# Down projections in pairs behind every second step, two convolutions moved inside images, products summed in twos

**Profiler page.** How to read it: one execution, slowest core, us unless ns; L and a number is a source line. 1 busy time by engine, 2 the same in 40 slices (tenths; PEclk the granted TensorE clock), 3 DMA queues, 4 the chain that set the end, 5 groups by cost and what they waited for, 6 DMA issues and landing times.

```text
span 485.8 us, 7865 instructions; the slowest of 8 cores (483.8 to 485.8 us)
## 1 busy us (share of the span) xinstructions
PE 397.2 (82%) x2128; PEld 180.6 (37%) x2128; DVE 297.2 (61%) x375; ACT 207.4 (43%) x295; POOL 217.2 (45%) x233
## 2 busy tenths in 40 slices
PE   0000003899999999999999999999999999999995
PEld 0000003794343333653333346533333433333331
DVE  2677777834765578457547753565477556555556
ACT  1000000445668655454745544446445454544542
POOL 6000600000106752975656368316563783666662
PEclk9999999999999999999999999999999999999999
DMA  8999999550045566038460904260606048051600
GB/s 235 312 326 320 325 323 315 121 133 2 1 101 142 107 144 147 3 92 189 96 141 10 211 6 109 50 150 0 146 8 149 1 114 191 5 117 34 149 18 17
DMA packets 11465, 61.44 MB, mean 126 GB/s; under 512 B 1568, under 2 KB 4128, under 8 KB 9248
## 3 DMA queue, kind: packets, MB, share of 16 engines
q1 hardware_dynamic: 10992, 59.01, 46.4%
q10 hardware_dynamic: 432, 1.94, 1.8%
HBM read 54.93 MB, written 3.61 MB: 121 GB/s over the span
## 4 chain that ended last, share of the span: by engine, by line
PE 79%; DMA 14%; DVE 4%; issue 1%; ACT 0%; SPq 0%; DVEq 0%; ACTq 0%
PE slot L1228 45%; PE ye L1234 24%; DMA amring<-in_x 14%; PE slot L1080 8%; DVE amall L795 3%; PE slot L1147 1%; PE slot L1158 1%; DVE amall L826 1%; PE slot L1168 1%; DVE acc L1029 0%; PE slot L1136 0%; ACT q_own L682 0%; PE slot L1130 0%; ACT s L733 0%; DVE qtmp L857 0%
## 5 line engine op out<-in xcount | busy, mean ns | idle before, releaser
L1228 PE MATMUL slot<-tok,mstage 64*128 64x392 f32 x1152 | 229.8, 516 | 0.0
L994 DVE SCALAR_TENSOR_TENSOR h<-slot,packed,s 128x784 f32<-128x784 f32 x144 | 148.9, 1034 | 129.3 <-ACT s L733 123.2
L733 ACT ACTIVATE s<-slot,packed 128x784 f32<-128x784 f32 x144 | 131.7, 914 | 140.3 <-PE slot L1228 137.7
L1228 PEld LDWEIGHTS slot<-tok,mstage 64*128 64x128 f32 x1152 | 98.7, 186 | 120.5 <-issue 85.2
L1234 PE MATMUL ye<-h,w_sb 128*64 128x392 f32 x572 | 125.5, 517 | 0.0
L571 POOL TENSOR_TENSOR pprod<-yes,amring 128x392 f32<-128x392 f32 x62 | 63.5, 1025 | 64.1 <-ACT yes L743 60.4
L586 POOL TENSOR_TENSOR acc<-acc,prod 128x392 f32<-128x392 f32 x62 | 63.0, 1016 | 27.5 <-DVE prod L1021 14.0
L586 POOL TENSOR_TENSOR acc<-acc,pprod 128x392 f32<-128x392 f32 x62 | 63.4, 1022 | 13.0 <-DVE prod L1018 6.8
L795 DVE TENSOR_REDUCE amall<-amring 128x1 f32<-128x1568 f32 x28 | 50.0, 1786 | 19.0 <-DMA amring<-in_x 18.7
L1234 PEld LDWEIGHTS ye<-h,w_sb 128*64 128x64 f32 x572 | 28.4, 134 | 79.6 <-issue 79.6
L743 ACT ACTIVATE yes<-ye,packed 128x392 f32<-128x392 f32 x82 | 47.6, 580 | 0.0
(11 more groups left out here) (109 smaller groups left out, 192.9 us busy)
## 6 DMA issues: line engine op xcount, KB each, us to landing
amring<-gates_d SPq DMA_DIRECT2D x32, 784.0 KB, 9.6
amring<-in_x SPq DMA_DIRECT2D x29, 784.0 KB, 8.1
out<-acc SPq DMA_DIRECT2D x16, 196.0 KB, 9.3
xin<-in_x SPq DMA_DIRECT2D x3, 784.0 KB, 7.8
q_oth<-q_own SPq DMA_DIRECT2D x6, 391.5 KB, 10.8
amring<-in_x SPq DMA_DIRECT2D x3, 392.0 KB, 7.8
mstage<-in_w ACTq DMA_DIRECT2D x1, 1152.0 KB, 8.7
packed<-in_consts ACTq DMA_DIRECT2D x1, 456.0 KB, 8.4
```

Source lines behind the costliest of these rows:

```text
L733: act.activation(s_sb[kk % 2][:], g_slot(kk)[:, :, 0:TN], ACT.Silu, bias=b13_sb[:, expert_of(k), 0:1]).then_inc(s_done, 1)
L994: dve.scalar_tensor_tensor(h_sb[kk % H_RING][:], u_slot(kk)[:, :, 0:TN], b13_sb[:, expert_of(k), 1:2], s_sb[kk % 2][:], ALU.add, ALU.mult) ...
L1228: return pe.matmul(out[:, a, 0:TN], mstage[rows, expert_of(k), w], tok[p % 2][rows, t * TN:(t + 1) * TN], start=True, stop=True)
```

**Old kernel.**

| what | before |
| --- | --- |
| time, median of 3 runs | 485.39 us |
| the profiled execution: its own time | 487.45 us |
| its span on the slowest core | 485.8 us |
| TensorE matmuls (PE) busy | 397.2 us, 82% |
| VectorE (DVE) busy | 297.2 us, 61% |
| ScalarE (ACT) busy | 207.4 us, 43% |
| GpSimd (POOL) busy | 217.2 us, 45% |
| chain that ended last | PE 79%, DMA 14%, DVE 4% |
| gate and up products (L1228) | 1152 instructions, 229.8 us busy |
| down projections (L1234) | 572 instructions, 125.5 us busy |
| convolutions (L1080) in the chain | 8% |

**Task.**

```python
def _L0_conv_ref(x, weight, bias):
    dqx, dqw = _fake_quant(x, weight)   # amax of |x| over batch, height, width
    out = lax.conv_general_dilated(dqx, dqw, window_strides=STRIDE, padding=PADDING, ...)
    return out + bias[None, :, None, None]

def _forward(x, gn_scale, gn_bias, Wg, w1, b1, w3, b3, w2, b2, sw1, sb1, sw3, sb3, sw2, sb2):
    xn = group_norm(x, gn_scale, gn_bias)
    t = jnp.transpose(xn, (0, 2, 3, 1)).reshape(-1, C)
    probs = jax.nn.softmax(t @ Wg, axis=-1)
    topw, topi = jax.lax.top_k(probs, TOP_K)              # 2 of 8 experts
    topw = topw / jnp.sum(topw, axis=-1, keepdims=True)
    gates = jnp.zeros((T, E), t.dtype).at[jnp.arange(T)[:, None], topi].set(topw)
    g = jnp.einsum('tc,eci->tei', t, w1) + b1[None]
    u = jnp.einsum('tc,eci->tei', t, w3) + b3[None]
    h = jax.nn.silu(g) * u
    ye = jnp.einsum('tei,eic->tec', h, w2) + b2[None]
    routed = jnp.einsum('tec,te->tc', ye, gates)
    shared = jax.nn.silu(t @ sw1 + sb1) * (t @ sw3 + sb3) @ sw2 + sb2
    return x + moe_out                                    # moe_out = routed + shared
```

**Patch.**

- The down projection of a step no longer stands behind each step: after every odd step TensorE makes two, those of the step two back and of the step before. ScalarE's evictions follow the same order.
- The convolutions of images 2 and 3 move from between the images to steps 30 and 60, that is within images 0 and 1, and the statistics, norm and routing that follow from them move too.
- The small matmuls of norm and routing now stand between the gate and the up products of their step, and all write one of the two down banks in place of a slot.
- In images 1 to 3 VectorE adds its products up in twos, so GpSimd makes six additions a tile where it made eight.
- Image 0's gated products start at step 17 in place of 14. Gate and up products count a semaphore for each half.

```diff
@@ -56,23 +56,26 @@
-MEAN_AT = [-2, 12, of(1, 2), of(2, 2)]
-VAR_AT = [-1, 13, of(1, 4), of(2, 4)]
-RSTD_AT = [-1, 13, of(1, 5), of(2, 5)]
-XN_AT = [(), (17, 19), of(1, 8, 10), of(2, 8, 10)]
-ROUTE_AT = [0, 21, of(1, 14), of(2, 14)]
-LOGITS_AT = [1, 22, of(1, 15), of(2, 15)]
-TOP_AT = [(0, 0, 1, 1, 2, 2, 3, 3, 4, 4, 5, 5), (23, 24, 25, 26, 26, 27, 27, 28, 29, 29, 30, 31),
-          of(1, 16, 16, 18, 18, 20, 20, 22, 22, 24, 24, 26, 26), of(2, 16, 16, 18, 18, 20, 20, 22, 22, 24, 24, 26, 26)]
-TANH_AT = [4, 29, of(1, 23), of(2, 23)]
-GATES_AT = [6, 31, of(1, 28), of(2, 28)]
-VALUES_AT = [6, 27, of(1, 24), of(2, 24)]
-ROWS_AT = [10, 35, of(1, 33), of(2, 33)]
-QUANT_AT = [(), (), (11, 12), of(1, 6, 12)]
-ROUND_AT = [(), (), (13, 15), of(1, 12, 18)]
-STATS_AT = 6, 7, 8, 9
-SHARED_AT = 7, 8, 9, 10
-FIRST_MIX = 14
+CONV_AT = {2: 30, 3: of(1, 24)}
+STATS_AT = [(), (7, 7, 8, 9), (31, 32, 33, 34), of(1, 26, 28, 30, 32)]
+MEAN_AT = [-2, 12, 36, of(1, 34)]
+VAR_AT = [-1, 14, of(1, 2), of(2, 0)]
+RSTD_AT = [-1, 13, 36, of(1, 35)]
+XN_AT = [(), (17, 19), of(1, 6, 8), of(2, 4, 6)]
+ROUTE_AT = [0, 22, of(1, 12), of(2, 10)]
+LOGITS_AT = [2, 24, of(1, 14), of(2, 12)]
+TOP_AT = [(1, 1, 2, 2, 3, 3, 4, 4, 5, 5, 6, 6), (24, 25, 27) + 9 * (29,),
+          of(1, 14, 14, 16, 16, 18, 18, 20, 20, 22, 22, 24, 24), of(2, 12, 12, 14, 14, 16, 16, 18, 18, 20, 20, 22, 22)]
+TANH_AT = [5, -1, of(1, 21), of(2, 19)]
+GATES_AT = [7, 29, of(1, 26), of(2, 24)]
+VALUES_AT = [7, 29, of(1, 25), of(2, 23)]
+ROWS_AT = [10, 32, of(1, 30), of(2, 28)]
+QUANT_AT = [(), (), (10, 11), of(1, 6, 8)]
+ROUND_AT = [(), (), (12, 14), of(1, 10, 12)]
+SHARED_AT = 8, 10, 11, 12
+FIRST_MIX = 17
+
+TANH_BEHIND = 2
 XH = 2
 SHIFTS = 4
@@ -132,7 +135,7 @@
     if p == 0 and k < TILES:
         return SHARED_AT[k]
     if p == 0:
-        return max(k + LAG + 1, FIRST_MIX + (k - TILES) * 7 // 8)
+        return max(k + LAG + 1, FIRST_MIX + (k - TILES) * 3 // 4)
     return of(p, k) + LAG + (1 if on_pool(p, k) else 0)
@@ -150,8 +153,26 @@
     return (POOL_MIXES if on_pool(p, k) else V_MIXES).index((p, k)) + 1
+def in_pair(p, k):
+
+    return p > 0 and k >= TILES and not on_pool(p, k) and not in_tail(p, k)
+
+
+def second(p, k):
+    return in_pair(p, k) and expert_of(k) % 4 == 0
+
+
+PAIRS = [m for m in MIXES if second(*m)]
+SUMS = [m for m in MIXES if m[1] >= TILES and (not in_pair(*m) or second(*m))]
+
+
+def pair_at(p, k):
+    return mix_at(p, k) + 1
+
+
 def added(p, k):
-    return E * TILES * p + k - TILES + 1
+
+    return SUMS.index((p, k if (p, k) in SUMS else k + 2)) + 1
 def routed(p, k):
@@ -291,8 +312,7 @@
         def aux(n, what):
-            at = AUX_AT[n, what]
-            return u_slot(at)[:, 1, :] if at >= 0 else ye[1]
+            return ye[1]
         def down_bank(kk):
...
@@ -604,7 +624,7 @@
                 at = now
                 if on_pool(p, k):
                     gate(p, k)
-                if not in_tail(p, k):
+                if (p, k) in SUMS and not in_tail(p, k):
                     add(p, k)
         @block.scalar
...
@@ -745,13 +765,16 @@
                                ).then_inc(ye_read, 1)
             for p in range(N_IMG):
-                if p and p + 1 < N_IMG:
-
-                    act.wait_ge(mixed_v, mix_count(p - 1, TILES - 1))
-                    for t in range(TILES):
-                        evac(p + 1, (p + 1) % 2, t)
                 for k in range(STEPS):
                     kk = of(p, k)
+                    for n in range(2, N_IMG):
+                        if kk == CONV_AT[n]:
+
+                            act.wait_ge(mixed_v, mix_count(n - 2, TILES - 1))
+                            for t in range(TILES):
+                                evac(n, n % 2, t)
+                                if n == 2 and t == TANH_BEHIND:
+                                    tanh(1)
                     for n in range(N_IMG):
                         if kk == MEAN_AT[n]:
                             group_mean(n)
@@ -764,10 +787,10 @@
                         if kk == ROWS_AT[n]:
                             gate_rows(n)
                     silu(p, k)
-                    if kk > LAG:
-                        q, m = divmod(kk - LAG - 1, STEPS)
-                        if not direct(q, m):
-                            expert_out(q, m)
+                    if kk % 2:
+                        for done in (kk - LAG, kk - 1):
+                            if done >= 0 and not direct(*divmod(done, STEPS)):
+                                expert_out(*divmod(done, STEPS))
                     for n in range(N_IMG):
                         if kk == TANH_AT[n]:
                             tanh(n)
...
@@ -1028,12 +1051,21 @@
                 dve.wait_ge(acc_done, added(p, k) - 1)
                 dve.tensor_tensor(sums[:], sums[:], product(p, k)[:], ALU.add).then_inc(acc_done, 1)
-            def statistics(n):
-
-                for t in range(TILES):
-                    stats(n, n % 2, t)
-                dve.wait_ge(st_done, TILES * (n + 1))
-                aggregate(n)
+            def pair(p, k):
+
+                other = product(p, k - 2)
+                dve.wait_ge(mixed_v, mix_count(p, k))
+                dve.tensor_tensor(product(p, k)[:], product(p, k)[:], other[:], ALU.add).then_inc(paired, 1)
+
+            def statistics(kk):
+
+                for n in range(N_IMG):
+                    for t in range(len(STATS_AT[n])):
+                        if STATS_AT[n][t] == kk:
+                            stats(n, n % 2, t)
+                    if kk in STATS_AT[n][-1:]:
+                        dve.wait_ge(st_done, TILES * (n + 1))
+                        aggregate(n)
             def mixes(kk):
...
@@ -1120,8 +1149,7 @@
             def aux_free(n, what):
                 pe.wait_ge(aux_read, aux_use(n, what))
-                if AUX_AT[n, what] > 0:
-                    pe.wait_ge(s_done, AUX_AT[n, what])
+                wait_bank(pe, AUX_AT[n, what] - 3)
             def group_mean(n):
                 aux_free(n, "mean")
@@ -1235,40 +1263,51 @@
                                     h_sb[kk % H_RING][:, a, :], start=True, stop=True)
                 ins.then_inc(y_done, 1)
-            def gate_products(kk, conv_before):
-
-                if kk % STEPS < 2 and conv_before:
-
-                    pe.wait_ge(conv_read, TILES * (kk // STEPS + 1) + (TILES if kk % STEPS else 2))
+            def conv_left(kk, tiles):
+
+                for n, at in [(1, 0), *CONV_AT.items()]:
+                    if at == kk:
+                        pe.wait_ge(conv_read, TILES * n + tiles)
+
+            def gate_products(kk):
+
+                if kk == 0:
+                    pe.wait_ge(xn_first, len(XN_ON_V))
+                    pe.wait_ge(xn_done, xn_parts(0))
+                conv_left(kk, 2)
+                conv_left(kk - 1, TILES)
                 if kk > 1:
                     pe.wait_ge(h_done, kk - 1)
-                up(g_slot(kk), kk, GATE, 0)
-                up(g_slot(kk), kk, GATE, 1).then_inc(g_done, 1)
-
-            def up_products(kk, conv_before):
-
-                if kk % STEPS == 0 and conv_before:
-                    pe.wait_ge(conv_read, TILES * (kk // STEPS + 1) + 3)
+                for a in range(2):
+                    up(g_slot(kk), kk, GATE, a).then_inc(g_done, 1)
+
+            def up_products(kk):
+
+                conv_left(kk, 3)
                 if kk:
                     pe.wait_ge(s_done, kk)
-                if kk in AUX_AT.values():
-                    pe.wait_ge(aux_read, aux_up_to(kk))
-                up(u_slot(kk), kk, UP, 0)
-                up(u_slot(kk), kk, UP, 1).then_inc(u_done, 1)
+                for a in range(2):
+                    up(u_slot(kk), kk, UP, a).then_inc(u_done, 1)
             def down_projection(kk):
                 if kk >= 0:
                     wait_bank(pe, kk - 2)
+                    if kk % 2:
+
+                        pe.wait_ge(aux_read, aux_up_to(kk + 2))
                     pe.wait_ge(h_done, kk + 1)
                     whole_down(kk)
             for p in range(N_IMG):
-                conv_before = p + 1 < N_IMG
                 for k in range(STEPS):
                     kk = of(p, k)
+                    for n in range(2, N_IMG):
+                        if kk == CONV_AT[n]:
+                            conv(n)
+                    gate_products(kk)
                     for n in range(N_IMG):
                         if kk == MEAN_AT[n]:
                             group_mean(n)
@@ -1280,15 +1319,11 @@
                             logits(n)
                         if kk == ROWS_AT[n]:
                             gate_rows(n)
-                    gate_products(kk, conv_before)
-                    up_products(kk, conv_before)
-                    down_projection(kk - LAG)
-                if p + 2 < N_IMG:
-                    conv(p + 2)
-
-            wait_bank(pe, ALL_STEPS - 4)
-            pe.wait_ge(h_done, ALL_STEPS - 1)
```

(38 more changed lines are left out.)

**Predicted.** TensorE was taken to bound the kernel from the expert steps to the end. 485.4 us less 16 for pairs plus 3 for small products and their bank gave 472.4; it predicted 472.5 us, range 467 to 480.

**Outcome.** Run time went up by 0.7%.

The kernel became slower: 488.75 us (median of 4 runs, 488.60 to 488.87) against 485.35 us before (4 runs, 485.22 to 485.41), ratio 1.007, 95% interval 1.0053 to 1.0088. The forecast was 472.5 us.

A forecast was written before the change was run, and what follows sets the result against it.

The forecast's parts named there:

- TensorE sets the time: From the start of the expert steps to the end, TensorE's rows follow without idle time; 79% of the span is on it.
- two steps fall from 4.66 to 4.43 us: Expert steps in pairs: 2.96 + 0.81 + 0.66 = 4.43 us, 0.23 less per pair, 16 us over 71 pairs.
- The second down projection: Of two down projections in a row on TensorE, the second adds 0.66 us instead of 0.81.
- the 2.96 that one place had shown: Two steps' gate and up products in a row take 2.96 us, 0.08 under twice 1.52, as at 115.49 to 118.45.
- the gain comes from fewer changes between the two shapes of weights: On TensorE, the 0.23 us saved per pair was put down to fewer changes between the two weight shapes.
- a way to end slower: Odd step's up products wait for the even step's silu; 0.3 us later in every pair gives 490 us; slower given 0.09.
- the small products cost 3 us more: Norm and routing products between gate and up: twelve shape changes at about 0.15 us, some 2 us, plus about 1 for the bank.
- The bank's part: Small products share a down bank that VectorE must free first, costing about 1 us.
- VectorE has slack: During the expert steps VectorE, ScalarE and GpSimd have slack, as TensorE sets the time.
- sums in twos buy nothing by themselves: Fewer GpSimd additions, two of eight per tile of images 1 to 3, gain nothing by themselves.
- the convolutions only move: The two moved convolutions each take as long as before, and the stages around them get time to catch up.
- the tail stays: The end of the kernel stays as it was, with no term in the sum.

**Why the prediction was wrong.**

The forecast was 13 us faster; the kernel became 3.4 us slower (485.35 to 488.75 us). The main cause is where the small matmuls of norm and routing now stand: between gate and up products, in a bank shared with the down projections. The forecast put 3 us on them. Put back ahead of the gate products, in a slot, with everything else kept, the kernel took 480.25 us, 8.5 us less. The second cause, left out of the forecast, is VectorE's order: with the products of two steps an image (the shared expert's even rows) moved ahead of the hidden values alone it took 482.77 us, 6.0 us less. With both it took 475.44 us, faster than before by 1.9% and near the forecast, though pairs bring some 5 us less than forecast.

Point by point:

- That TensorE sets the time: right before the change. After it, it is no longer the whole story, because a schedule with nearly every wait hidden was replaced by one where some are not. TensorE was busy 5.5 us less (397.2 to 391.7) in a kernel that took 3.4 us more.
- That two steps fall from 4.66 to 4.43 us, 16 us in all: right in direction, mis-sized. Two steps took 4.50 us, from 4.65, so pairs bring about 11 us. A kernel with single down projections and the small products ahead took 486.45 us, 11.0 us more than the one with pairs, the small products ahead and VectorE's new order. The second down projection did add only 0.66 us, as forecast. The 16 gate and up instructions in a row took 3.03 us, twice the 1.52 of one step, and not the 2.96 that one place had shown ahead of the change.
- That the gain comes from fewer changes between the two shapes of weights: the rows support it. In the lines below, of the kernel after, PE's weight loads idle 0.56 us at the change to the down projection and 0.19 us between two down projections; within a run of one shape they idle for long (0.53 us) only while they wait for a silu.

```profile
427.42 0.91 ACT L753 ACTIVATE s<-slot,packed 128x784 f32<-128x784 f32 x1 [0.30 <-PE slot L1256]
...
428.44 0.33 PEld L1256 LDWEIGHTS slot<-tok,mstage 64*128 64x128 f32 x4 [0.53 <-issue]
...
429.33 0.20 PEld L1262 LDWEIGHTS ye<-h,w_sb 128*64 128x64 f32 x4 [0.56 <-issue]
...
429.71 0.14 PEld L1262 LDWEIGHTS ye<-h,w_sb 128*64 128x64 f32 x2 [0.19 <-issue]
```

  The Trainium skill, page "TensorEngine Tiling (Array Packing)", section "Key Properties", says that changing the tiling mode drains TensorE, and not a mere change of tile within it. The trace agrees: but for that wait, the longer idle time stands at the change of shape.
- The forecast named a way to end slower: the odd step's up products are due just when the even step's silu ends, and might be 0.3 us late in every pair. It is real but smaller. The silu in the lines above ends at 428.33 and the loads behind it start at 428.44. Every 4 further gate and up instructions in a row add 0.66 us (in PE's timeline rows of 4, 8 and 12 last 0.93, 1.59 and 2.25 us), which would make 2.91 us for 16; the rows last 3.10. So 0.19 us of every pair goes to that silu, and with it all that the missing change of shape would have given between two steps.
- That the small products cost 3 us more: this term failed most. It counted twelve of them at one change of shape each, 2 us, and 1 us for the bank; there are eighteen inside steps, and their place and bank cost 8.5 us. The bank's part came as forecast: it is freed by a VectorE row that stands behind a hidden row, and three small products wait for it, 1.1 us in all. Left out was ScalarE's queue. It copies the small result ahead of that step's silu, so the silu starts late and the next step's up products wait for it, 0.47 us at each of the three group means inside steps. The pair of steps with image 3's group mean took 6.03 us, and 4.94 with the small product ahead. These waits are 2.5 us of the 8.5. Most of the rest is in TensorE's busy time, 391.7 us with the small products inside and 387.1 with them ahead. Inside, a small product brings two changes of shape (gate products to it and back), ahead of the gate products one more than stood there anyway. A step without changes would take 1.98 us by its 12 instructions at 0.66 us for four, and it took 2.33, so one of its two changes costs some 0.18 us and eighteen of them 3 us, by estimate. What is left of the 8.5 was not taken apart, and no run changed the place and the bank separately.
- Not in the sum at all: for the shared expert VectorE frees the bank by a row queued behind a step's hidden values; the down projection that reuses the bank came two steps after that row, and with pairs it comes one step after it. TensorE stood still for 1.32, 1.23, 0.58 and 0.58 us at these places. In the two long ones VectorE's row was also held up by GpSimd: a product ahead of it took 1.29 and 1.11 us in place of 0.56.
- That VectorE has slack, and sums in twos buy nothing by themselves: they bought nothing, and cost. With no sums in twos the kernel took 485.37 us, 3.4 us less, though VectorE is busy for 64% of the span; a part of it is the same wait as that for the shared rows, and another is four waits of TensorE for a hidden row (0.9 us), which went too. Whether the sums still cost anything once the shared rows stand ahead was not measured. The share of busy time said nothing of what stands ahead of a row that TensorE waits for.
- That the convolutions only move: right. From the first convolution row to the next step each took 9.0 us before and after (201.02 to 210.07 us and 185.47 to 194.52 us). The kernel with single down projections and the small products ahead, which keeps the moved convolutions and routing and the sums in twos, was only 1.6 us slower than before.
- That the tail stays: not quite. From the first down projection behind the last gate and up products to the very last one TensorE took 1.84 us before and 2.30 after, as one of them now waits 0.58 us for VectorE.

The traces give nearly the same account. From the first convolution matmul to the last down projection TensorE took 387.7 us before (92.27 to 479.95) and 390.8 after (90.38 to 481.17), 3.1 more. In the same stretch the small products put back ahead gave 7.6 us (to 383.2), the shared rows moved ahead 5.1 (to 385.7), and both together 12.6 (to 378.2), so here the two losses add up. Pairs took off 10.8 us. The difference of 3.1 + 10.8 - 12.6 = 1.3 us is left for routing's other places, the sums in twos and the tail; it agrees with the 1.6 us by which the kernel without pairs and with the small products ahead was slower than before, and was not taken apart further.

**What to carry to other kernels.**

Regrouping work on the bounding engine takes away the gaps that hid other engines' latencies: write down, for each buffer it then reuses sooner, which row frees it and what stands ahead of that row in its engine's order. Check this for rare work too (here eighteen small products among 144 steps), as each rare place can cost more than all the gain of several regular ones. And when a change has several parts and the sum comes out wrong, repair one wait at a time: here the regrouping was worth 11 us all along, hidden under 13 us that two small edits gave back.

**What the runs showed of the hardware.**

- A second down projection of the same shape behind the first adds 0.66 us, and the same pair of matmuls behind the other shape takes 0.81. Gate and up products show the other change: 8 instructions would take 1.32 us at 0.66 for four, and take 1.52. So a change from 64x128 to 128x64 weights and back costs some 0.35 us (0.15 and 0.20).
- ScalarE and VectorE take their rows in program order, ready or not: in the rows of the group mean, ScalarE did three short rows ahead of a silu whose gate products had long been made, and in the start of image 1 a row that freed a bank stood behind a hidden row and a product that TensorE did not need. The Trainium skill, page "TensorE: Matmul & The Clock Gate", section "Architectural detail: the array is 16× 32×32, not 1× 128×128", says that ScalarE and VectorE are strict FIFO while TensorE can pull weight loads ahead. The first half agrees with these rows (0.47 and 1.32 us of waits). Of the second half the rows show that the weights of 12 of 16 instructions are loaded in 1.62 us from the start of a row that lasts 3.11.

```profile
330.29 1.62 PEld L1256 LDWEIGHTS slot<-tok,mstage 64*128 64x128 f32 x12 [0.61 <-issue]
330.29 3.11 PE L1256 MATMUL slot<-tok,mstage 64*128 64x392 f32 x16
```

- The granted clock was 0.997 to 0.999 of full speed on all cores after the change and 0.997 to 1.000 before, that is the 2.4 GHz level, so none of the difference is the clock's.
- A product on VectorE with both inputs in SBUF takes 0.55 to 0.57 us when GpSimd is idle as it starts. In the trace after the change nine such rows started with 0.32 us or more left of a GpSimd row, and each took 0.42 us more than what was left (0.74 to 1.30 us; 1.29 with 0.87 left). Rows with one input in PSUM (L1041) took 0.61 to 0.62 us with GpSimd running or not.
- Two edits of order moved the time of 488.75 us by 1.2% (VectorE's rows alone, the same instructions) and 1.7% (TensorE's small matmuls, with the bank that they write).
